# Post-norm attention block with a mixture of experts: zero fill and output bias moved, tiles 8 to 15 and the last up product reordered

**Profile.** How to read it: one execution, slowest core, us unless ns; L and a number is a source line. 1 busy time by engine, 2 the same in 40 slices (tenths; PEclk the granted TensorE clock), 3 DMA queues, 4 the chain that set the end, 5 groups by cost and what they waited for, 6 DMA issues and landing times.

```text
span 1110.5 us, 16104 instructions
## 1 busy us (share of the span) xinstructions
PE 1050.1 (95%) x5574; PEld 734.1 (66%) x5574; DVE 715.0 (64%) x1183; ACT 560.4 (50%) x984; POOL 550.4 (50%) x303
## 2 busy tenths in 40 slices
PE   4899999999899998999999888899999999999995
PEld 3777645465464655545445557678899999998884
DVE  4337978878678786887887346353376666664163
ACT  4220465656456564665755543532356656663125
POOL 2100488988769988788988972056000000004500
PEclk9899999999899999999999999899999999999998
DMA  8656351423615145241442464162367777775603
GB/s 283 194 177 190 88 131 49 98 65 81 166 48 137 26 110 138 54 118 48 98 160 86 133 190 152 38 208 45 84 198 220 217 231 224 229 209 121 89 1 151
DMA packets 165333, 146.79 MB, mean 132 GB/s; under 512 B 44097, under 2 KB 128321, under 8 KB 165008
## 3 DMA queue, kind: packets, MB, share of 16 engines
q1 hardware_dynamic: 158608, 129.97, 41.8%
q0 software_dynamic: 6656, 15.93, 5.2%
HBM read 85.75 MB, written 35.67 MB: 109 GB/s over the span
## 4 chain that ended last, share of the span: by engine, by line
PE 78%; DVE 6%; SPq 4%; ACT 4%; DMA 3%; issue 3%; POOL 2%; ACTq 0%; DVEq 0%
PE bank L797 19%; PE bank L943 12%; PE bank L891 10%; PE bank L956 10%; PE bank L1087 9%; PE bank L879 8%; PE bank L852 3%; PE bank L1001 2%; PE bank L968 2%; DVE mx L1557 1%; SPq L457 1%; SPq L470 1%; DMA xr<-in_L_attn_x_dram 1%; PE bank L804 1%; DMA raw<-in_L_ffn_W_dram 1%
## 5 line engine op out<-in xcount | busy, mean ns | idle before, releaser
L1308 ACT ACTIVATE prob<-bank 128x512 f32<-128x512 f32 x512 | 290.1, 597 | 207.0 <-PE bank L943 199.2
L1557 DVE TENSOR_REDUCE mx<-bank 128x1 f32<-128x512 f32 x512 | 325.1, 680 | 86.3 <-PE bank L891 83.3
L722 POOL TENSOR_TENSOR psum<-psum,prob 128x1024 f32<-128x1024 f32 x156 | 366.9, 2385 | 5.5 <-ACT prob L1308 5.5
L943 PE MATMUL bank<-Qs,Ks 97*128 97x512 f32 x512 | 210.0, 428 | 0.9 <-DMA Qs<-mrow 0.9
L891 PE MATMUL bank<-Ks,Qs 96*128 96x512 f32 x512 | 185.7, 407 | 3.3 <-DVE mx L1557 1.8
L943 PEld LDWEIGHTS bank<-Qs,Ks 97*128 97x128 f32 x512 | 95.4, 190 | 106.4 <-ACT prob L1308 73.3
L956 PE MATMUL bank<-prob,V 128*32 128x512 f32 x1024 | 131.1, 602 | 0.0
L891 PEld LDWEIGHTS bank<-Ks,Qs 96*128 96x128 f32 x512 | 97.4, 190 | 50.2 <-DVE mx L1557 21.8
L776 POOL DMA_DIRECT2D oe_d<-oe_sb x16 | 8.7, 546 | 231.2 <-ACT oe_sb L1441 230.1
L722 POOL TENSOR_TENSOR psum<-prob,prob 128x1024 f32<-128x1024 f32 x32 | 75.8, 2390 | 67.9 <-ACT prob L1308 38.7
L879 PE MATMUL bank<-xThi,Wsl 128*128 128x512 f32 x256 | 100.6, 404 | 7.9 <-DMA bcol<-in_L_attn_bk_dram 7.1
(11 more groups left out here) (243 smaller groups left out, 2082.8 us busy)
## 6 DMA issues: line engine op xcount, KB each, us to landing
raw<-in_L_ffn_W_dram SPq DMA_DIRECT2D x120, 256.0 KB, 3.7
Ks<-plane_khi SPq DMA_DIRECT2D x64, 128.0 KB, 2.6
Qs<-plane_qhi SPq DMA_DIRECT2D x64, 128.0 KB, 2.3
raw<-in_L_ffn_sw_dram SPq DMA_DIRECT2D x30, 256.0 KB, 4.2
xin<-in_L_attn_x_dram SPq DMA_DIRECT2D x16, 256.0 KB, 5.3
v_d<-v_sb POOLq DMA_DIRECT2D x16, 256.0 KB, 3.3
Wsl<-wt_d SPq DMA_DIRECT2D x16, 256.0 KB, 3.7
Ks<-plane_klo SPq DMA_DIRECT2D x32, 128.0 KB, 2.5
```

Of the source, the lines that this page charges most:

```text
L722: po.tensor_tensor(psum[:, pr], (prob[0] if kc == 1 else psum)[:, pr], prob[kc % RING][:, pr], ALU.add).then_inc(sem("sum_done"), 1)
L943: nc.tensor.matmul(score_at(v, i), Ks[v.b][0:97, hh, kc * P:(kc + 1) * P], Qs[v.b][0:97, hh, v.hf * HALF:(v.hf + 1) * HALF], start=True, s ...
L1308: ACTV(prob[kc % RING][:, hh, :], score_at(v, i), ACT.Exp, scale=SCALE).then_inc(sem("exp_done"), 1)
L1557: ins = RED(mx[(hf + ahead) % 2][:, 4 * hh + qt, part:part + 1], src, AX.X, ALU.max)
```

**Starting point.**

| | value |
|---|---|
| median of 3 runs | 1114.56 us |
| profiled execution, its own time | 1112.12 us |
| its span | 1110.5 us |
| TensorE matmul busy | 1050.1 us (95%) |
| VectorE busy | 715.0 us (64%) |
| ScalarE busy | 560.4 us (50%) |
| GpSimd busy | 550.4 us (50%) |
| share of the chain that ended last: TensorE / VectorE / ScalarE | 78% / 6% / 4% |
| TensorE busy, 645 to 665 us / its granted clock | 16.69 of 20 us / 1.00 |
| 665 to 675 us | 7.81 of 10 us / 0.83 |
| 675 to 685 us | 8.69 of 10 us / 1.00 |
| 685 to 700 us | 10.74 of 15 us / 0.91 |
| 700 to 720 us | 19.01 of 20 us / 0.81 |
| 1090 to 1110.5 us | 7.80 of 20.5 us / 0.75 |

**Task.**

```python
x = layernorm(x + attention(x))         # [2, 1024, 512], 16 heads of 32, each projection W + 0.5 * A B, with bias
x = layernorm(x + moe(x))               # 8 experts, hidden 704, top 1, 256 slots per expert

def moe(x):                             # T = 2048 tokens
    probs = softmax(x @ Wg); eidx = argmax(probs); gate = probs[eidx]
    pos = rank of the token within its expert; keep = pos < 256
    xd[eidx * 256 + pos] = x            # zeros where no token lands
    oe = (silu(xd @ W1) * (xd @ W3)) @ W2
    return oe[slot] * gate * keep + (silu(x @ sw1) * (x @ sw3)) @ sw2
```

**Patch.**

- The zero fill of the slot array goes out in two parts, behind halves 2 and 6, and no longer in four.
- The output bias of tiles 0 to 7 is added by VectorE (a second addition per tile, into the projection's bank); GpSimd adds it for tiles 8 to 15 alone.
- The strings of the last three halves have another order.
- The loads of projection inputs (`at`) and of x rows (`xr`) are issued tile by tile; the first shared weights are loaded among tiles 12 to 15.
- TensorE, behind the last half: projections 8 to 11, transposes 0 to 7, logits 0, projections 12 to 15, transposes 8 to 11, logits 1, transposes 12 to 15. ScalarE and VectorE are reordered to match.
- In the last 512 tokens, the up product of chunk 5 goes ahead of the down product of chunk 3, and its hidden rows go to a buffer of their own (`last_hid`). Output rows 0 to 3 are normalised behind step 3, rows 4 to 11 behind step 5, rows 14 and 15 on VectorE.

```diff
@@ -101,25 +101,21 @@
...
        "ip m mppm rqvvimn p m p mh mm v "
        "mp mzqp")
-LAST_FIRST = ("m v mom m lm mm v mmm em - "
-              "mm m m m m m vi m mvm - "
-              "vi ii v rmm - v nmm - hmm mv "
-              "mz mm")
-LAST_EVEN = ("mvl m mm l mm m e m mm pmo "
-             "iqp - ppmi mm vvm pm i pm p pqm "
-             "- mmp p mvvr i ppn h vvv p pq "
-             "pz pq")
-LAST_ODD = ("- - - - le i - pi i v "
-            "- p - o - - pp vv - p "
-            "- i ppp vqnv p h qppqpvvz q - pp "
-            "pp lve")
+LAST_FIRST = ("m vmo m ml m mmv m mm ie m "
+              "mm v m mm m iv - mmm - m "
+              "m iv mmi r vm n v m mm hv "
+              "m mzm")
+LAST_EVEN = ("m vl mm mlm mm om e mm m pmi "
+             "- pm mpmqm ipm v mp p pp mmm q "
+             "vivv p - rpi pnhq p vv - pz qpp "
+             "p v")
+LAST_ODD = ("- - - - - vle - pi - - "
+            "oq pp ipvi i - qp p - pp n "
+            "vv - pq p - - php vvp z pq "
+            "pp lvve")
 HALVES = 4 * NG
-ZERO_HALVES = (2, 4, 6, 8)
+ZERO_HALVES = (2, 6)
 SUMS = [7] * (HALVES - 3) + [6, 7, 6]
-
-
-RESIDUAL_BEHIND = {-2: {1: [0], 2: [1], 3: [], 4: [2], 5: [3], 6: []},
-                   -1: {1: [4], 2: [5], 3: [6], 4: [7], 5: []}}
@@ -357,6 +353,7 @@
...
     hid = [[ffn(f"hid{i}{s}", [P, 512], FR) for s in ("hi", "lo")] for i in range(2)]
     oe_sb = [ffn(f"oe_sb{i}", [P, D], F32) for i in range(2)]
+    last_hid = xdi[0][:].bitcast(FR)
     block = ctx.enter_context(nc.Block())
@@ -526,17 +523,20 @@
...
             if v.last and v.slot == 2:
                 load_bo(v)
-                load_at(0)
+                for t in range(4):
+                    load_at(t)
             if v.last and v.slot == 3:
-                load_at(1)
-                load_xr(1)
+                for t in range(4, 8):
+                    load_at(t)
+                    load_xr(t)
             if not v.proj or v.slot % 2:
                 next_mrow(v)
...
                 store(v)
             if v.last and v.slot == 3:
-                load_at(2)
-                load_xr(2)
+                for t in range(8, 12):
+                    load_at(t)
+                    load_xr(t)
             if v.n in ZERO_HALVES:
                 clear(ZERO_HALVES.index(v.n))
@@ -559,7 +559,8 @@
...
                 sp.dma_start(f32(wo[s][:]), wt_d[3, s]).then_inc(sem("wo_ld"), 16)
             sp.wait_ge(sem("pj_done"), PROJECTED)
-            load_xr(0)
+            for t in range(4):
+                load_xr(t)
         def load_bo(v):
@@ -568,21 +569,20 @@
...
             sp.wait_ge(sem("st_full"), v.halves(HG * KC))
-        def load_at(i):
-
-            sp.wait_ge(sem(f"at_st{i % 2}"), 32 * (2 * NG + i // 2))
-            for t in range(4 * i, 4 * i + 4):
-                if t >= 4:
-                    sp.wait_ge(sem("o_full"), t - 3)
-                for s in range(2):
-                    sp.dma_start(f32(at[t % 4][s][:]), attn_cols[s][:, :, t * P:(t + 1) * P]).then_inc(sem(f"at_ld{t % 4}"), 16)
-
-        def load_xr(i):
-
-            for t in range(4 * i, 4 * i + 4):
-                if t >= 4:
-                    sp.wait_ge(sem("y_done"), t - 3)
-                sp.dma_start(xr[t % 4][:], x_rows[t * P:(t + 1) * P, :]).then_inc(sem(f"xr_ld{t % 4}"), 16)
+        def load_at(t):
+
+            if t % 4 == 0:
+                sp.wait_ge(sem(f"at_st{t // 4 % 2}"), 32 * (2 * NG + t // 8))
+            if t >= 4:
+                sp.wait_ge(sem("o_full"), t - 3)
+            for s in range(2):
+                sp.dma_start(f32(at[t % 4][s][:]), attn_cols[s][:, :, t * P:(t + 1) * P]).then_inc(sem(f"at_ld{t % 4}"), 16)
+
+        def load_xr(t):
+
+            if t >= 4:
+                sp.wait_ge(sem("y_done"), t - 3)
+            sp.dma_start(xr[t % 4][:], x_rows[t * P:(t + 1) * P, :]).then_inc(sem(f"xr_ld{t % 4}"), 16)
         def store(v):
@@ -628,12 +628,13 @@
...
             load_set(sw1, sw3, sw2, 0, chunks)
-        sp.wait_ge(sem("den_done"), 4 * NG)
-        load_shared((13, 0), (13, 1))
         store(Half(NG - 1, 4, True))
-        load_at(3)
-        load_xr(3)
-        load_shared((2, 0), (2, 1), (13, 2), (13, 3), (13, 4), (2, 2), (13, 5), (2, 3), (2, 4), (2, 5))
+        for t in range(12, NT):
+            load_at(t)
+            load_xr(t)
+            if t == 13:
+                load_shared((13, 0))
+        load_shared((13, 1), (2, 0), (2, 1), (13, 2), (13, 3), (13, 4), (2, 2), (13, 5), (2, 3), (2, 4), (2, 5))
         in_set = [kc for c in range(1, FC) for kc in CONV_BEFORE[c]]
@@ -671,7 +672,10 @@
...
         for t in range(NT):
-            sp.wait_ge(sem("out_rdy"), t + 1)
+            if t < 14:
+                sp.wait_ge(sem("out_rdy"), t + 1)
+            else:
+                sp.wait_ge(sem("out_rdy_v"), t - 13)
             sp.dma_start(out_rows[t * P:(t + 1) * P, :], rows(t)).then_inc(sem("out_st"), 16)
         sp.wait_ge(sem("out_st"), 16 * NT)
@@ -721,13 +725,10 @@
...
                     po.tensor_tensor(psum[:, pr], (prob[0] if kc == 1 else psum)[:, pr], prob[kc % RING][:, pr],
                                      ALU.add).then_inc(sem("sum_done"), 1)
-                if n >= HALVES - 2:
-                    for t in RESIDUAL_BEHIND[n - HALVES][kc]:
-                        residual(t)
         def residual(t):
-            if t == 0:
+            if t == NT // 2:
                 po.wait_ge(sem("bo_ld"), 16)
             po.wait_ge(sem(f"xr_ld{t % 4}"), t // 4 * 16 + 16)
@@ -1079,12 +1080,13 @@
...
             mm.then_inc(sem("ab_full"), 1)
-        def down_tiles(c, tiles):
+        def down_tiles(c, tiles, last=False):
             products = SPLIT if c < FC - 1 else ((0, 0), (0, 1))
             for i in tiles:
                 for k, (a, p) in enumerate(products):
-                    mm = nc.tensor.matmul(bank[4 + i], hid[c % 2][a][:, i * P:(i + 1) * P], w2[p][:, c, :],
+                    lhs = last_hid if last else hid[c % 2][a][:]
+                    mm = nc.tensor.matmul(bank[4 + i], lhs[:, i * P:(i + 1) * P], w2[p][:, c, :],
                                           start=c == 0 and k == 0, stop=c == FC - 1 and k == len(products) - 1)
             return mm
@@ -1107,15 +1109,13 @@
...
         for t in range(8, 12):
             project(t)
-        turn_x1(0, 4)
-        for t in (12, 13):
+        turn_x1(0, 8)
+        logits(0)
+        for t in range(12, NT):
             project(t)
-        turn_x1(4, 8)
-        logits(0)
-        for t in (14, 15):
-            project(t)
+        turn_x1(8, 12)
         logits(1)
-        turn_x1(8, NT)
+        turn_x1(12, NT)
         pe.wait_ge(sem("y_done"), NT)
         up(0, 0, 0, 512, tokens(0))
@@ -1203,19 +1203,20 @@
...
             if c == 1:
                 pe.wait_ge(sem("acc_done"), 12)
-            if c < FC - 1:
+            if c < FC - 2:
                 down(c - 1, q3, again, 512)
+        down(FC - 3, q3, again, 512)
         pe.wait_ge(sem("conv2"), again + FC)
         pe.wait_ge(sem("hid_lo"), q3 + (FC + 1))
-        down_tiles(FC - 2, (0, 1, 2))
+        down_tiles(FC - 2, (0, 1))
         pe.wait_ge(sem("hid_lo"), q3 + (FC + 2))
         for i in (0, 1):
-            down_tiles(FC - 1, (i,)).then_inc(sem("last_full"), 1)
-        down_tiles(FC - 2, (3,))
+            down_tiles(FC - 1, (i,), last=True).then_inc(sem("last_full"), 1)
         for i in (2, 3):
-            down_tiles(FC - 1, (i,)).then_inc(sem("last_full"), 1)
+            down_tiles(FC - 2, (i,))
+            down_tiles(FC - 1, (i,), last=True).then_inc(sem("last_full"), 1)
@@ -1351,9 +1352,10 @@
...
-        ac.wait_ge(sem("wgp_zero"), 2)
-        ac.wait_ge(sem("wg_ld"), 16)
-        ACTV(wgp[0][:, :, 0:E], wg_raw[:], ACT.Identity).then_inc(sem("wgp_hi"), 1)
+        def wgp_split():
+            ac.wait_ge(sem("wgp_zero"), 2)
+            ac.wait_ge(sem("wg_ld"), 16)
+            ACTV(wgp[0][:, :, 0:E], wg_raw[:], ACT.Identity).then_inc(sem("wgp_hi"), 1)
         def x1_hi(start, stop):
@@ -1376,15 +1378,16 @@
...
                 ACTV(w2[0][:, c], raw2[c % 2][:], ACT.Identity).then_inc(sem("conv2_hi"), 1)
-        def step(c, q, width):
+        def step(c, q, width, last=False):
             r, p0 = c % 2, tail(c)
...
             ACTV(sa[r][p0:P, 0:width], bank[2 * r][0:P - p0, 0:width], ACT.Silu).then_inc(sem("sa_rdy"), 1)
             ac.wait_ge(sem("h_done"), q + (c + 3))
-            ac.wait_ge(sem("used2"), q + (c + 1))
-            ACTV(hid[r][0][p0:P, 0:width], sa[r][p0:P, 0:width], ACT.Identity).then_inc(sem("hid_hi"), 1)
+            if not last:
+                ac.wait_ge(sem("used2"), q + (c + 1))
+            ACTV((last_hid if last else hid[r][0][:])[p0:P, 0:width], sa[r][p0:P, 0:width], ACT.Identity).then_inc(sem("hid_hi"), 1)
         def steps(q, width, own, ahead, between=None, slots=None, turned_after=3):
@@ -1406,18 +1409,21 @@
...
                      ACT.Identity).then_inc(sem("xd_hi"), 1)
-        x1_hi(0, 4)
```

(51 more changed lines are left out.)

**After the run.** The edit saved 2.5% of the run time.

The kernel after takes 1085.37 us (median of 4 runs, 1083.77 to 1087.61), the kernel before 1114.32 us (median of 4, 1111.93 to 1114.78). The ratio is 0.9746 with a 95% interval of 0.9723 to 0.9768: 28.3 us less, between 25.9 and 30.9. The two profiled executions differ by a little less, 1110.5 against 1084.1 us of span, because the profiled run of before (1112.12 us) lay 2.2 us under its median.

The account below looks back on a forecast made before the run. TensorE was taken to bound the kernel, with gains only where it idled. Gains of 3.5 + 6 + 3.8 + 0.7 = 14 us, less 1.5 us for new waits, gave 1102 us, range 1096 to 1108.

Parts of the forecast that it names:

- The zero fill: Filling the slot array with fewer but larger zero fills: set at nil, together with less time at the low clock.
- new waits: Waits that the new orders bring, anywhere in the kernel: 1.5 us taken off the summed gain.
- Less time at the low clock: TensorE spending less time at its low clock: set at nil, together with the fewer but larger zero fills.
- End of attention: Last two halves: eight bias additions leave GpSimd, for whose sums TensorE waited 4.9 us; 3.5 us gained.
- Tiles 8 to 15: Before the feed-forward: earlier x rows and reordered transposes and normalising remove 6 us of 10.4 us of TensorE waits.
- The tail: Last 512 tokens: chunk 5's up product directly behind chunk 4's, 3.8 us; two output rows on VectorE, 0.7 us.
- two output rows on VectorE: End of the tail: they halve a 2.9 us stretch, but the stores then bound it; 0.7 us gained.
- The earlier Silu: In the tail: ScalarE's activation on the up products comes 4.9 us earlier, after which TensorE rather than ScalarE limits.
- The way to a slower kernel: Last two halves: VectorE's extra addition and the reordered strings hold up scores; near 1118 us, chance of slower 0.04.

**Why the direction was right and the size was not.**

The change takes 28.3 us off. Forecast were 14 us of gain less 1.5 us for new waits, 1102 us, with 1096 us as the low end. TensorE is busy 95% of the time in the kernel before and sets its time. In the two traces it stands idle 16.7 us less and needs 9.7 us less for the same 5574 matmuls. The largest single cause, and the main cause of what was missed, is the zero fill: with it alone moved, the kernel before became 8.9 us shorter.

- **The zero fill was set at nil. This is the step that failed.** It was dismissed as fewer but larger fills, without asking what came next in the queue. The parts behind halves 4 and 8 stood ahead of the loads of the next group's projection weights on SyncE's queue: a pair of weight issues took 6.07 us there instead of 1.68, and TensorE waited 4.0 and 3.1 us for the bias column issued behind them, and then ran at half clock. With only the fill moved, the kernel before took 0.992 of its time. In four parts of the old size, but at harmless places, it took 0.9923. With the fill put back into the kernel after, 9.9 us returned. The place is the cause. Over the whole run the trace of before lists this wait with 7.1 us; the prediction rested on waits from 560 us on, where the larger parts of the change lie.
- **Less time at the low clock was set at nil too, and this failed as well.** It added to the waits. In the two intervals around the weight loads 3.8 of the 8.5 us gained are busy time of TensorE for the same matmuls; in the last four intervals of attention 2.2 us (118.30 to 116.06); from there to the feed-forward 1.4 us (40.23 to 38.88). The clock granted at the feed-forward's start, 0.81 from 700 to 720 us before, was 1.00 from 680 to 700 us after. That last part is not the change's alone: with only the fill moved, the first 60 up products already took 13.98 us (14.00 in the kernel after), where the other three kernels with the old order took 15.2 to 15.3.
- **End of attention: 3.5 us were forecast from taking eight bias additions off GpSimd, 7.8 us measured for the stretch.** The mechanism was right: these additions delayed GpSimd's sums, and TensorE waited 4.9 us for the sums. The size was off, because only part of that wait was counted and nothing for the slower matmuls. Moving the bias alone was worth 6.2 us with the old order strings (4.5 us idle, 1.6 us busy) and 5.8 us with the new, and the new order of the last halves, to which nothing was assigned, another 1.7 to 2.0 us.
- **Tiles 8 to 15: 6 of 10.4 us of waiting were forecast to go, 5.4 us measured** from the end of attention to the first up product. The sum came near partly by luck: 4.0 us of it are idle time, and the other 1.4 us are the busy time that was set at nil. The 2.3 us wait ahead of tile 11's projection is gone. It was put down to late x rows alone; they begin its chain, but what held VectorE in front of the row addition was the split of the router's weights (4.19 us idle). The wait for the transposes' banks fell only from 8.1 to 6.2 us, though all four of tiles 8 to 11, and not three, leave their banks before the 2.93 us of normalising. The four kernels with the old order took 49.9 to 51.4 us for this stretch and the three with the new order and the bias on VectorE 45.2 to 46.2; no run took this part alone.
- **The tail: 3.8 us were forecast from the order of the products and 0.7 us from two output rows on VectorE, 4.1 us measured,** in the traces (30.3 to 26.2 us) and with this stage alone on the kernel before (ratio 0.9963). The earlier Silu came as forecast (13.3 us behind the start of chunk 4 before, 8.4 us after), and so did the end of TensorE's products. That TensorE alone would then limit did not hold: VectorE's eight operations on the last four tiles did, and of TensorE's 4.6 us they left 4.0. The two output rows on VectorE were worth 0.1 us: the rows were ready 1.4 us sooner, and from the aggregation of the last statistics to the end of the span it still took 7.37 us instead of 7.43. The forecast had named the stores as the bound, and they took nearly all of it: the last one went out 0.9 us after the last row was ready, where before it went out at once. No run had the rows on one engine.
- **1.5 us were taken off for new waits.** None showed: in the last four intervals of attention TensorE waited 0.4 us in all, and VectorE took the bias without holding up scores more than before (0.4 us of waiting for its row maxima, against 1.0).
- **The way to a slower kernel** (VectorE's second addition holding up scores in the single bank) did not happen: 116.42 us for the stretch, against 124.24.

By the ledger of the two traces: fill 8.5, end of attention 7.8, tiles 8 to 15 5.4, tail 4.1, and 2.2 us between the first up product and the last 512 tokens, of which 1.3 us are the first 60 up products of the chain, in 14.00 us instead of 15.31. That is 28.0 us; the start was 1.4 us longer and the other intervals 0.2 us, leaving the 26.4 us between the spans. The start is not touched by the change, and the first copy fell between 154.96 and 158.37 us in the runs here.

**What to carry to other kernels.**

Bulk work that nobody waits for still has a place in a queue. Before costing it at nil, list what is issued directly behind it and who waits for that; move it to where the next entries are not urgent (that alone took 8.9 us off here). Price a wait of TensorE at its idle time plus the slower matmuls behind it: here 4.7 us of idle time came with 3.8 us in one place and 4.5 us with 1.6 us in another. When an order is changed to free one engine, look which engine ends last behind it.

**What the runs showed of the hardware.**

- A fill of 1 MB, issued in 0.48 us, took 7.8 us to land, and the next issues on the same queue were held: one weight issue took 5.40 us, where the median of the sixteen is 0.63 us. The Trainium skill, "DMA: Bandwidth & Descriptors", section "Issuing engines are not separate DMA queues", calls the time to initiate a DMA usually small beside the DMA itself; directly behind this fill it was 5.40 us beside a median landing time of 3.7 us, and there the measurement decides.
- Two parts of 2 MB landed in about 11 to 12 us and cost TensorE nothing where no weight loads followed.
- A wait of 4.0 us was followed by matmuls at a granted clock of 0.50 and then 0.60 for some 6 us; the one of 0.8 us at the same place in the kernel after left the clock at 1.00. Around the fourth group's loads a wait of 1.7 us left it at 1.00 in the kernel after (425 to 431 us), and one of 1.8 us was followed by 0.54 (427 to 430 us) with the old order strings put back into it.
